# Late routed units at two pieces a step, and a router that does not wait for the shared units

**Profiler page.** The page is one execution under the profiler, slowest core; times in us unless marked ns, Lnnn a source line. Parts: engine busy times, 40 slices in busy tenths (PEclk is TensorE's granted clock), DMA queues, the critical chain, the costliest instruction groups (busy, mean ns, idle before and its releaser), DMA issues.

```text
span 2525.0 us, 29195 instructions; the slowest of 8 cores (2493.9 to 2525.0 us)
## 1 busy us (share of the span) xinstructions
PE 1555.5 (62%) x7736; PEld 757.0 (30%) x7736; DVE 1914.8 (76%) x1558; ACT 1568.9 (62%) x2879; POOL 374.4 (15%) x302
## 2 busy tenths in 40 slices
PE   3624345455474655445646577657878767679995
PEld 1201111111132211112322243224444433246662
DVE  1286999999999999999799999989898993310003
ACT  5634865655688576647786687586677754244443
POOL 0000000000000500000005011001764420212220
PEclk9857577767787777667867788778999988889998
DMA  9497444443644556585723144243466637789975
GB/s 201 129 154 113 107 93 109 112 87 106 191 133 109 82 122 132 98 179 110 176 65 94 40 158 171 83 143 93 162 229 237 218 125 260 230 277 314 309 241 214
DMA packets 83119, 391.91 MB, mean 155 GB/s; under 512 B 21356, under 2 KB 30188, under 8 KB 55176
## 3 DMA queue, kind: packets, MB, share of 16 engines
q0 software_dynamic: 26272, 183.69, 31.5%
q1 hardware_dynamic: 56680, 206.28, 25.3%
HBM read 420.42 MB, written 123.64 MB: 215 GB/s over the span
## 4 chain that ended last, share of the span: by engine, by line
issue 33%; PE 24%; DVE 15%; DMA 13%; ACT 11%; another core or an unknown queue 2%; DVEq 1%; POOL 1%; SPq 0%; ACTq 0%; POOLq 0%
PE ps_y L1636 6%; DVE abv L1154 5%; PE ps_a L1665 5%; PE ps_c L1682 4%; DMA scr_y<-ysc,sinfo 4%; DVE hv L1143 4%; PE ps_f L1546 3%; ACT abv L1440 3%; PE ps_f L1584 2%; DMA bcrep<-scr_bc 1%; DMA wa<-scr_e 1%; DMA scr_x<-xt 1%; DMA wr<-scr_out 1%; PE ps_f L1560 1%
## 5 line engine op out<-in xcount | busy, mean ns | idle before, releaser
L1143 DVE TENSOR_TENSOR_SCAN hv<-abv 128x2056 f16<-128x2056 f16 x256 | 1136.6, 4440 | 49.6 <-ACT abv L1440 31.1
L1440 ACT ACTIVATE abv<-ds,kc 128x512 f16<-128x512 f16 x1024 | 654.4, 711 | 68.5 <-DVE hv L1143 49.8
L1636 PE MATMUL ps_y<-abv,km 128*128 128x512 f16 x1024 | 357.5, 484 | 503.6 <-DVE abv L1154 503.4
L1133 DVE TENSOR_TENSOR abv<-ds,bcrep 128x2048 f16<-128x2048 f16 x256 | 309.3, 1208 | 63.2 <-PE ps_y L1636 47.5
L1154 DVE TENSOR_TENSOR abv<-hv,bcrep 128x2048 f16<-128x2048 f16 x256 | 312.2, 1220 | 3.9 <-DMA bcrep<-scr_bc 3.9
L1636 PEld LDWEIGHTS ps_y<-abv,km 128*128 128x128 f16 x1024 | 102.7, 111 | 691.4 <-issue 647.9
L1546 PE MATMUL ps_f<-xlnT,wr 128*128 128x512 bf16 x896 | 250.9, 434 | 30.1 <-ACT zr L1322 16.0
L1682 PE MATMUL ps_c<-wa,hT 128*128 128x512 bf16 x800 | 197.1, 399 | 33.0 <-ACT hT L1406 16.8
L1028 DVE BATCH_NORM_STATS2 bst<-ps_f 128x6 f32<-128x512 f32 x6 | 4.2, 698 | 268.8 <-PE ps_f L1702 268.8
L1406 ACT ACTIVATE hT<-ps_a,b 128x256 bf16<-128x256 f32 x304 | 126.1, 470 | 126.0 <-PE ps_a L1665 125.2
L1633 PE MATMUL ps_y<-xr,dd 128*128 128x512 f16 x64 | 30.8, 482 | 233.3 <-DVE zr L1161 197.7
(11 more groups left out here) (230 smaller groups left out, 1931.8 us busy)
## 6 DMA issues: line engine op xcount, KB each, us to landing
wa<-scr_e POOLq DMA_DIRECT2D x68, 1024.0 KB
scr_e<-e_w POOLq DMA_DIRECT2D x30, 2048.0 KB, 13.9
wr<-scr_in SPq DMA_DIRECT2D x24, 1024.0 KB, 8.3
bcrep<-scr_e SPq DMA_DIRECT2D x20, 1024.0 KB
bcrep<-scr_bc SPq DMA_DIRECT2D x32, 512.0 KB, 7.9
xt<-x SPq DMA_DIRECT2D x30, 512.0 KB, 5.0
wr<-scr_out SPq DMA_DIRECT2D x14, 1024.0 KB, 8.6
wa<-scr_e SPq DMA_DIRECT2D x12, 1024.0 KB
```

The costliest lines, as they stand in the source:

```text
L1133: v.tensor_mul(bv[:, step % 2, :, 2:T + 2], wdt[:, s_ % 2, :].unsqueeze(1).broadcast_to((128, 4, T)), brep[:, 4 * j:4 * j + 4, :]).then_in ...
L1143: v.tensor_tensor_scan(hv[:].rearrange("p n t -> p (n t)"), av[:, step % 2].rearrange("p n t -> p (n t)"), bv[:, step % 2].rearrange("p n ...
L1440: inst = s.activation(av[:, step % 2, n, 2:T + 2], dtv[:, s_ % 2, :], ACT.Exp, scale=k_a[:, g, 4 * j + n:4 * j + n + 1])
L1636: inst = t.matmul(YB[:], k_eyh, bv[:, step % 2, n, 2:T + 2], start=False, stop=(j == 3 and n == 3))
```

**Old kernel.**

| what | value |
|---|---|
| time, median of three runs | 2533.83 us (2529.21 to 2538.06) |
| span of the profiled execution, slowest core | 2525.0 us (cores 2493.9 to 2525.0) |
| TensorE busy, matmuls | 1555.5 us, 62% |
| VectorE busy | 1914.8 us, 76% |
| ScalarE busy | 1568.9 us, 62% |
| GpSimd busy | 374.4 us, 15% |
| the scan, one step | 4440 ns x256, 1136.6 us |
| loads of expert weights in two queues | 1024.0 KB each |

**Reference program.**

```python
def step(h, inp):                       # state-space layer, scanned over l
    dA_t, dBx_t, C_t = inp
    h = dA_t * h + dBx_t
    y_t = jnp.einsum('bdn,bn->bd', h, C_t)
    return (h, y_t)
...
y = jnp.swapaxes(ys, 0, 1) + x_ * D
y = y * jax.nn.silu(z)
return jnp.einsum('ble,ed->bld', y, out_proj_w)

shared = jax.nn.relu(xt @ sW1 + sb1) @ sW2 + sb2     # mixture of experts
probs = jax.nn.softmax(xt @ router_W + router_b, axis=-1)
top_p, top_i = jax.lax.top_k(probs, K)               # K = 3 of E = 15
cw = cw.at[jnp.arange(n)[:, None], top_i].set(top_p)
h = jax.nn.relu(jnp.einsum('nd,edh->neh', xt, eW1) + eb1)
ye = jnp.einsum('neh,ehd->ned', h, eW2) + eb2
return (shared + jnp.einsum('ned,ne->nd', ye, cw)).reshape(b, l, d)

x = x + _layernorm(ssm(_layernorm(x)))
x = x + _layernorm(moe(_layernorm(x)))
```

**Change tried.** The first half's routed units from expert 3 on are placed at two pieces a step of the scans instead of three. Their list then does not end before the last scan: 34 pieces, the greater part of the unit of expert 11 and those of experts 12, 13 and 14, follow it at one piece a step, from step 265 on. The two last shared units, the first half's combination and the second half's routed units all come later by those steps. The last quarter's transposes, logits and router are put at fixed steps behind the last scan, where before they were counted from the first of the two last shared units. The stores of the normed rows are moved to fixed steps too, and the loads for the first half's combination are all issued five steps into the first of the last shared units.

```diff
-    s = run([(0, e, 0, 0) for e in range(3, NE)], each(192 + 21, 3))
+    s = run([(0, e, 0, 0) for e in range(3, NE)], each(192 + 21, 2))
...
-                f = UNITS[S14].at[("w1", 0)]
-                n = o + 6 + tb if tb < 2 else f - 3 + 3 * tb
+                n = o + 6 + 2 * tb if tb < 2 else o + 9 + tb
                 p.put(p.pe, n, "x3T", q - 1, tb)
...
-            a = f.at[("w1", 3)] + 5 if q < NQ else f.at[("w1", 0)] + 9
+            a = f.at[("w1", 3)] + 5 if q < NQ else o + 15
             p.put(p.dve, a, "r_max", q - 1)
...
-                    if tb < 2:
-                        store_x3(NQ - 1, tb)
+                if step > LAST and step - LAST in (7, 9, 11, 13):
+                    store_x3(NQ - 1, (step - LAST - 7) // 2)
...
-        for tb in range(2, 4):
-            put_moe(UNITS[S14].at[("w1", 0)] + tb - 1, "x3", NQ - 1, tb)
...
-            soon = LAST + 2 if b < 2 else UNITS[S14].at[("w1", 0)] if b < 4 else comb_steps()[(h, b - 4)] + 4
+            soon = UNITS[S14].at[("w1", 0)] + 5 if b < 4 else comb_steps()[(h, b - 4)] + 4
             put_moe(soon if h == 0 else last_z.at[("w2", 1, 1)] + 2, "xc", h, b)
```

More of the change, by code:

```diff
@@ L871, in sp_prog @@
                         load_e(*task[1:])
-                    elif task[0] == "x3":
-                        store_x3(*task[1:])
                     elif task[0] == "cw":
```

**Estimate beforehand.** Up to the last scan VectorE was taken to bound the kernel, behind it TensorE and the loads. 54 - 8 + 25 - 18 - 14 = +39 us, from 2534 to 2573 us, range 2535 to 2602 us.

**Effect.** New time over old: 1.0204, so slower.

The change took 2587.22 us (median of four runs, 2580.8 to 2627.2), against 2535.94 us for the kernel before (2529.21 to 2583.26, with the runs taken beside it). The ratio is 1.0204, with a 95% interval of 1.0175 to 1.0234: slower by 2.04%, some 52 us. The forecast had been 39 us. In some executions the cores of a die show a lower granted clock and take longer (the longest run of either kernel here, and four of the eleven runs of the last experiment, the profiled one among them); the ratios and their intervals go by the other runs alone.

The account below looks back on a forecast made before the run.

Parts of the forecast that it names:

- Moved work: Behind the last scan: 34 pieces, 3.4 routed units at 16.0 us each, add 54 us.
- What the scans give back: In the scans: two pieces a step return most of VectorE's waits for TensorE and ScalarE, an estimated 14 us.
- Scatter ahead of the late units: On GpSimd's in-order queue: the earlier scatter delays the second late unit's stores, holding up the third's output, 25 us standstill.
- Holes filled: In TensorE's idle time at the out-projection and shared units: moved work fills 8 us.
- Combination relieved: In the first half's combination: coming later, it no longer competes with the scatter, waits less for loads, saves 18 us.
- The way to the other side: Between 2082 and 2234 us: moved units fill all 50 idle us, router hidden, scans gain 14; about 2524 us; faster 0.09.

Follow-up runs that it names:

- the last experiment: The change with scatters put behind the shared units and late routed units at two and three pieces in turn, 13 behind the last scan: ratio 1.0076 to the kernel before.

**Why the prediction was right, and which terms were off.**

The main cause is the work that left the scans. Beside them, 34 pieces of routed units, the late units below, cost 18.7 us: the 43 scans from 212 on took 332.9 us at three pieces a step and 314.2 us at two. Behind the last scan, where little is left to run beside, each piece costs its own time on TensorE: with 13 pieces there in place of 34, and the router's scatters out of the way in both, the stretch was 34.1 us shorter, 1.62 us a piece, so 34 pieces are some 55 us. A trade of 55 us for 18.7 us is the larger part of the 52 us loss. With the late units put back at three pieces a step, and all else of the change kept, the kernel took 2532.86 us, 0.5% above before, in place of 2.04%.

- **Moved work, forecast at 54 us.** The 34 pieces were priced like the second half's units, 1165 matmuls in 166 us, and came out at 55. With the router put back behind them, TensorE was busy 54.09 us with them. Units at full speed elsewhere in the same trace are a good price for units that are moved.

- **What the scans give back, forecast at 14 us.** They gave 18.7. The forecast added up VectorE's waits for TensorE and for one step of ScalarE's, 10.3 and 5.3 us on one core, and took most of them. It left out a third, of the scan itself for ScalarE. In scans 212 to 255 of the slowest core the three were 10.3, 4.9 and 3.4 us before, 18.6 together; none was left after, and VectorE's idle time fell by 18.2 us.

- **Scatter ahead of the late units, forecast at 25 us.** GpSimd takes its tasks in order, and the earlier router puts its scatter of slots (twelve indirect stores) ahead of the late units' stores. The mechanism held: the twelve scatters with their landing and read-back took from 2139.62 to 2170.92 us, and TensorE stood 17.33 us on the slowest core for a gather behind them. With the scatters put behind the shared units and the rest of the change kept, the stretch fell by 21.9 us. One detail was off: it was told as a wait of results for their stores, and TensorE first waited for the last late unit's second gather, which stands in the same queue. ScalarE's wait for those stores ended 0.9 us after it.

- **Holes filled, forecast at -8 us: this step failed.** The moved work was to take up some idle time of TensorE beside the last out-projection and the two last shared units. The shared units' stretch did fall, from 40.8 to 30.9 us. But that idle time came with the last norms on ScalarE, and the late units, whose rows and results pass through ScalarE too, now meet them: on the slowest core TensorE waited 4.9, 1.5 and 1.8 us for it at the head of their stretch, and ran the first 23.6 us at a granted clock of 0.71 of full speed. It is not the early router alone that does this: with the router put back behind the late units, TensorE still waited 4.3 and 4.0 us for ScalarE there, at a clock of 0.72 over the first 18.3 us. Of the 92.7 us of the late units' stretch 55 are pieces and 21.9 the scatter; the 16 us left are more than the 10 us saved at the shared units. Some 5 of the 16 came with the early router: the stretch took 70.8 us with its scatters alone put behind, and 65.4 us with the router put back.

- **Combination relieved, forecast at -18 us: this step was mis-sized.** Adding up the first half's stored results was to wait less for loads, because it came after the scatters. It fell by 6.4 us, from 77.3 to 70.9. Its fifth block reuses the first one's buffers, and must have that one stored and the new rows loaded; the change left those loads where they were, four steps behind the first block. On the slowest cores TensorE waited 29.5 us for loads there before (17.7, 4.4, 3.7 and 3.7 us) and 28.5 us after (15.1, 9.9, 2.3 and 1.2). That scatters beside it cost something is seen too: with two pieces kept and the scatters back beside the combination, it took 78.6 and 80.0 us.

- **The way to the other side**, that the moved units fill the 50 idle microseconds behind the last scan whole, did not come about. Half of that idle time and more lies in the combination, which waits for stored results and for its own buffers, and the rest came with the norms; work put ahead of the combination pushes it later, and work put behind the norms meets them.

The sum of the measured terms: 55 of moved work, 21.9 of standstill, 6 of waits that the late units met (16 less the 10 saved at the shared units), less 6.4 of the combination and 1.6 of the out-projection, is 75 us behind the last scan; less 18.7 us of the scans, 56 us. The profiled spans differ by 57 us and the timed runs by some 52. Against the forecast of 39 us the holes cost 14 us more and the combination 12. The other terms came out 8 us lower together, so a part of the miss was cancelled by luck.

**What to carry to other kernels.**

Work that rides beside a bound engine is priced twice, by what it slows there and by its whole time where it will stand alone: here 18.7 us against 55, so it was cheap where it was, although it visibly slowed the scans. Idle time behind a chain of dependent steps is not room: before it is counted as filled, ask whether the moved work comes between two links of the chain or only ahead of them. A task that is put earlier on an in-order queue needs every later task of that queue checked, gathers as well as stores; here a long one put behind the last task that the late units waited for took 21.9 us off their stretch, and gave back 9.1 us in the combination, where it then ran.

**What the runs showed of the hardware that was not expected.**

The stretch of the late units was as long on cores that hardly waited for the gather: 17.33 us of wait on core 6, 1.43 us on core 2, and 91.6 and 91.1 us of stretch. Core 2 had lost its time earlier, between single matmuls of one product, while the scatters ran (TensorE's timeline after, core 2):

```profile
2144.30 0.38 PE L1662 MATMUL ps_a<-xgu,wa 128*128 128x256 bf16 x1 [2.22 <-issue]
2145.98 0.37 PE L1662 MATMUL ps_a<-xgu,wa 128*128 128x256 bf16 x1 [1.30 <-issue]
2147.64 0.37 PE L1662 MATMUL ps_a<-xgu,wa 128*128 128x256 bf16 x1 [1.28 <-issue]
```

These gaps wait for nothing that the profile shows, and add up to 9.0 us. TensorE was not alone in them: from 2139 to 2151 us, where they lie, the DMA engines were busy 0.09 of the time, and ScalarE stood 8.44 us in one wait whose releaser the profile does not know.

```profile
2139.00:2151.00 12.00, 2.94 (x10) 1.05 (x10) 0.00 (x0) 1.50 (x3) 6.70 (x7) 0.65 0.09 5
```

Such gaps stand on cores 0 to 3 alone (7.3, 2.3, 9.0 and 10.2 us), where TensorE waited 1.4 to 10.2 us for the gather; on cores 4 to 7 it waited 16.8 to 19.6 us. The stretch is 90.8 to 94.4 us on all of them. What makes the gaps stays open. They seem to have cost nothing on core 2, because TensorE still waited for the gather behind them; a reader who looks at one core alone would have named another cause.

Twelve scatters of 128 short rows each took GpSimd 14.8 us to issue (2139.62 to 2154.45), the landing 8.21 us more, and the read-back of the slots until the next gather 8.26 us (2162.66 to 2170.92): about half of what this scatter of slots cost GpSimd's queue was waiting, not issuing. On core 2 the landing took 2.36 us in place of 8.21.
